# Second cross-attention: value products grouped by three score steps, with six buffers of exponentials

## What was changed

Value products run at steps 1, 4, 7, ... (one step in three) for the three steps that lie four, three and two back, so there are 8 groups of 24 products per batch element where there were 12 groups of 16. There are six buffers of exponentials for four, and ScalarE may write one when the products of six steps back are done. After the last element, three steps' products are left for two. A product of fp32 is two instructions here, so the 8 products of two steps are 16 in the trace.

```diff
@@ cross_attention_1
     LAG = 2
+    JOINED = 3
...
-        p = [n.sb(f"c1_p{j}", [SP_MAX, HALF]) for j in range(4)]
+        p = [n.sb(f"c1_p{j}", [SP_MAX, HALF]) for j in range(2 * JOINED)]
@@ weigh
-                                  p[s % 4][0:r, q * 2 * L:(q + 1) * 2 * L], start=(c == 0), stop=(c == CH - 1))
+                                  p[s % (2 * JOINED)][0:r, q * 2 * L:(q + 1) * 2 * L], start=(c == 0), stop=(c == CH - 1))
@@ batch of TensorE
-                    for back in range(LAG + 1, LAG - 1, -1) if s % 2 else ():
+                    for back in range(LAG + JOINED - 1, LAG - 1, -1) if s % JOINED == 1 else ():
                         if s >= back:
                             weigh(b, u, s - back)
                         elif tail:
...
-            for s in range(NS - LAG, NS):
+            for s in range(NS - JOINED, NS):
                 weigh(B - 1, 1, s)
@@ batch of ScalarE
-                    if not (isinstance(b, int) and b == 0 and s < 4):
-                        act.wait_ge(s_pv, NS * b + s - 3)
+                    if not (isinstance(b, int) and b == 0 and s < 2 * JOINED):
+                        act.wait_ge(s_pv, NS * b + s + 1 - 2 * JOINED)
                     act.wait_ge(s_score, NS * b + s + 1)
                     for a in range(2):
-                        act.activation(p[s % 4][0:r, a * 4 * L:(a + 1) * 4 * L], ring[0:r, (2 * s + a) % RING, 0:4 * L],
+                        act.activation(p[s % (2 * JOINED)][0:r, a * 4 * L:(a + 1) * 4 * L], ring[0:r, (2 * s + a) % RING, 0:4 * L],
                                        ACT.Exp).then_inc(s_exp, 1)
```

## The program it belongs to

```python
def _L1_xattn_ref(x_to, x_from, Wq, bq, Wk, bk, Wv, bv, Wo, bo):
    H, DH = 16, 8
    q = jnp.einsum('btf,hfd->bhtd', x_to, Wq) + bq[None, :, None, :]
    k = jnp.einsum('bsf,hfd->bhsd', x_from, Wk) + bk[None, :, None, :]
    v = jnp.einsum('bsf,hfd->bhsd', x_from, Wv) + bv[None, :, None, :]
    scores = jnp.einsum('bhtd,bhsd->bhts', q, k) / jnp.sqrt(jnp.float32(DH))
    attn = jax.nn.softmax(scores, axis=-1)
    out = jnp.einsum('bhts,bhsd->bhtd', attn, v)
    concat = jnp.transpose(out, (0, 2, 1, 3)).reshape(out.shape[0], out.shape[2], H * DH)
    return concat @ Wo.T + bo
...
x = _layernorm(x + _L1_xattn_ref(x, ctx_1024, ...), axis=-1)
```

## Where the time went without the edit

| what | value |
|---|---|
| median of three runs | 2624.53 us |
| the profiled execution's own time | 2626.1 us |
| its span in the profile | 2624.3 us |
| TensorE products (PE), whole span | 2486.0 us, 95% |
| VectorE (DVE), whole span | 1682.1 us, 64% |
| ScalarE (ACT), whole span | 1341.8 us, 51% |
| value products of this stage | 3072, busy 170.4 us |
| score products of this stage | 768, busy 256.5 us |
| maximum products of this stage | 624, busy 217.3 us |
| reductions of them on VectorE | 624, busy 363.0 us |
| stage 1837 to 2425 us: PE, DVE, ACT busy | 570.66, 438.25, 386.30 of 588 us |

### One profiled run, no edit

How to read it: one execution, slowest core, us unless ns; L and a number is a source line. 1 busy time by engine, 2 the same in 40 slices (tenths; PEclk the granted TensorE clock), 3 DMA queues, 4 the chain that set the end, 5 groups by cost and what they waited for, 6 DMA issues and landing times. The chain is left out here.

```text
span 2624.3 us, 43837 instructions
## 1 busy us (share of the span) xinstructions
PE 2486.0 (95%) x13772; PEld 1820.6 (69%) x13772; DVE 1682.1 (64%) x3282; ACT 1341.8 (51%) x2338; POOL 954.7 (36%) x569
## 2 busy tenths in 40 slices
PE   8989999999999999999999988966999999999898
PEld 8857777777777777777777767853555555555676
DVE  5766665666666656656656658876877787784422
ACT  0255454544554455445544536622666666667554
POOL 1035455545545554555455541203122122211111
PEclk6699999999999999999999988976999999999899
DMA  3030000000000000000000000004333332331000
GB/s 99 1 94 24 1 23 24 23 0 23 23 11 13 23 23 0 23 23 23 0 23 12 0 1 1 0 1 133 80 75 73 90 79 62 85 79 35 1 3 9
DMA packets 24811, 86.39 MB, mean 33 GB/s; under 512 B 8233, under 2 KB 10726, under 8 KB 24070
## 3 DMA queue, kind: packets, MB, share of 16 engines
q1 hardware_dynamic: 24250, 84.98, 12.4%
q10 hardware_dynamic: 432, 0.07, 0.0%
HBM read 48.61 MB, written 0.82 MB: 19 GB/s over the span
## 5 line engine op out<-in xcount | busy, mean ns | idle before, releaser
L975 POOL TENSOR_TENSOR acc<-acc,p 120x800 f32<-120x800 f32 (+1 forms) x320 | 607.9, 1900 | 534.5 <-ACT p L913 526.4
L826 PE MATMUL pvb<-p,ctxN 120*128 120x400 f32 (+1 forms) x1536 | 582.3, 501 | 4.2 <-DVE oraw L1065 3.1
L1052 DVE TENSOR_TENSOR p<-ring,krs 120x800 f32<-120x800 f32 (+1 forms) x384 | 378.6, 988 | 265.8 <-PE ring L816 235.3
L892 ACT ACTIVATE sq<-knb 120x512 f32<-120x512 f32 (+1 forms) x368 | 220.0, 598 | 547.1 <-PE knb L748 331.9
L913 ACT ACTIVATE p<-p,bias 120x800 f32<-120x800 f32 (+1 forms) x384 | 366.9, 957 | 152.6 <-DVE p L1052 151.3
L2163 ACT ACTIVATE c_p<-c_ring 120x400 f32<-120x400 f32 (+1 forms) x768 | 338.8, 504 | 190.3 <-PE c_ring L2078 189.5
L826 PEld LDWEIGHTS pvb<-p,ctxN 120*128 120x128 f32 (+1 forms) x1536 | 289.0, 189 | 149.6 <-issue 4.3
L2275 DVE TENSOR_REDUCE c_mx<-c_aux 128x1 f32<-128x480 f32 (+3 forms) x624 | 363.0, 650 | 8.4 <-PE c_aux L2060 6.9
L814 PE MATMUL ring<-qp_high,ctx_high 128*120 128x400 f32 (+1 forms) x768 | 336.7, 438 | 7.8 <-DVE p L1052 7.8
L2078 PE MATMUL c_ring<-c_qstack,c_kstack 97*120 97x400 f32 (+1 forms) x768 | 256.5, 422 | 10.8 <-DMA c_qstack<-c_neg 7.0
L816 PE MATMUL ring<-qp_high,ctx_low 128*120 128x400 f32 (+1 forms) x768 | 264.7, 345 | 0.0
(11 more groups left out here) (288 smaller groups left out, 3968.6 us busy)
## 6 DMA issues: line engine op xcount, KB each, us to landing
c_kstack<-c_khigh SPq DMA_DIRECT2D x128, 180.5 KB, 3.8
ctx_in<-in_ctxT SPq DMA_DIRECT2D x16, 722.0 KB, 4.1
c_ctxT<-in_ctxT SPq DMA_DIRECT2D x16, 722.0 KB, 4.1
c_kstack<-c_klow SPq DMA_DIRECT2D x64, 180.5 KB, 3.7
ctxN<-in_ctxN SPq DMA_DIRECT2D x16, 720.0 KB
w_up<-in_w_up SPq DMA_DIRECT2D x2, 2048.0 KB
w_down<-in_w_down SPq DMA_DIRECT2D x1, 2048.0 KB
w_down<-in_w_down SPq DMA_DIRECT2D x1, 1024.0 KB
```

Source lines behind the costliest of these rows:

```text
L826: t = pe.matmul(pvb[:, a, 0:4 * L], ctxN[u][0:rows(c), c, :], p[s % 4][0:rows(c), a * 4 * L:(a + 1) * 4 * L], start=(c == 0), stop=(c == C ...
L975: pool.tensor_tensor(acc[half][0:r, :], acc[half][0:r, :], p[s % 4][0:r, :], ALU.add).then_inc(s_acc, 1)
L1052: dve.tensor_tensor(p[s % 4][0:r, :].rearrange("p (a h l) -> p a h l", a=2, h=4), ring[0:r, 2 * (i % 2):2 * (i % 2) + 2, 0:4 * L].rearrang ...
```

## Measured

The kernel now needs 1.6% more time.

The changed kernel took 2671.13 us (median; 2669.66 to 2671.43), the kernel before in the same comparison 2624.81 us. The ratio is 1.0165, 95% interval 1.0144 to 1.0186: 1.65% slower, 46.3 us. The direction was forecast; the size was forecast at 9.5 us, and the time lies outside the range.

The account below looks back on a forecast made before the run. The prediction took VectorE's row maxima to bound the middle of each batch element and TensorE the early steps. It summed 2624.5 + 14 - 3, rounded down for gaps that partly close, to 2634 us, range 2612 to 2648.

Parts of the forecast that it names:

- What limits the middle of an element: Middle of each batch element: VectorE's back-to-back row maxima, 0.57 us each, set the pace; TensorE, three banks away, mostly follows.
- The switch saved: Four of twelve switches into value products removed per batch element, about 0.22 us each, 14 us of TensorE time in all.
- VectorE's wait behind a longer group: Middle: groups longer by 0.30 us make VectorE wait about 0.2 us at four or five groups, 14 us in all.
- slack of 0.09 us: Spare time before VectorE's next reduction behind a group: result at 126.18, reduction due at 126.27 by its average rhythm.
- The early steps: TensorE is the limit there; through step 6 a gain of 0.2 us per batch element, counted as 3 us.
- The border between elements: One step's products move over from the element before: up to step 7, 0.22 us less and about 0.3 us more.
- The rival that TensorE's stream limits throughout: TensorE's stream is the limit everywhere, the 14 us of switches come off whole, 2611 us; chance of faster 0.25.

## Looking back

### Why the direction was right and the size wrong

The main cause of the loss, 46.3 us (2671.13 us after, 2624.81 us before), is that the value products had stood where TensorE would have waited anyway, and in groups just short enough that the engines reading its banks hardly ever ran dry. Grouping three steps gives up both. Groups of three in steps 10 to 19 alone cost 27.9 us (2655.45 for 2627.55 us), groups of three in the other steps alone 16.8 us (2644.30 us), together 44.7 us. The forecast missed by 1.95 us per batch element (2.65 us measured, 0.7 us forecast): 1.05 us lie in steps 7 to 20, where VectorE's waits were forecast too small, and 0.9 us in the steps before, forecast as a gain of 0.2 us. So the direction was right for a reason that holds, with less than half of its size, and the early steps were wrong in sign.

- *What limits the middle of an element.* The prediction said VectorE's row maxima, back to back at 0.57 us, and that TensorE's saving would be worth nothing there. Right: with the maxima taken over half the columns the kernel before fell from 2628.16 to 2605.05 us (ratio 0.9909). But that TensorE mostly follows was too strong. With one maximum product placed inside each group of three, which adds a switch, these steps became 0.25 to 0.41 us longer and the kernel took 2689.32 us, so TensorE is nearly full too. The Trainium skill says in "TensorEngine Tiling (Array Packing)", section "PSUM Bottleneck", that tiling speeds up TensorE and not the emptying of PSUM, which may then be the limit. Here the banks whose emptying sets the pace hold full-array products; the bank of the tiled ones is copied out twice per element, 0.37 us each time, so no run here shows that rule.

- *The switch saved.* Forecast at 0.22 us, and by the traces 0.14 us to leave and about 0.10 us to enter, 0.24 us in all, four times per element: right in size. The Trainium skill says in the same page, section "Key Properties", that changing the tiling mode drains TensorE; the traces fit that, with 0.48, 0.82 and 1.16 us for groups of 8, 16 and 24 instructions, of which 0.14 us doesn't grow with the group.

- *VectorE's wait behind a longer group, the term that was mis-sized.* Forecast: 0.2 us at four or five groups, 0.9 us per element. Measured: the starts of two row maxima around a group lay 0.34 to 0.53 us further apart than 0.57 us, at five groups (steps 7, 10, 13, 16, 19), 2.0 us in all. Two errors of one sign. The group grew by 0.34 us and not 0.30 us, since a step's eight instructions take 0.0425 us each. And there was no slack of 0.09 us to take from it. A reduction starts at the earliest 0.41 us after the start of its product, not 0.38 us, and in the kernel before the reduction behind the group started 0.41 to 0.44 us after its product at six of the seven groups of steps 7 to 19 (the one that the forecast expected at 2126.27 began at 2126.23, 0.43 us after its product at 2125.80). So the slack was 0.00 to 0.03 us, and the whole 0.34 us became waiting: 0.34 us at steps 7, 13 and 19. At steps 16 and 10 it was 0.42 and 0.53 us, since VectorE had less work in hand: the last product before the group started 0.89 and 0.78 us before its own reduction there, and 0.97 us in the three others. Steps 10 to 20 became 1.79 us longer, and 0.54 us with reductions over half the columns.

- *The early steps, the step that failed.* The prediction counted TensorE's work there as a sum and found a gain of 0.2 us through step 6. Measured: 0.71 us lost by then (0.34 in steps 0 to 2, -0.03 in steps 3 to 5, 0.40 in step 6). The count itself holds, but it put the waits that the products had covered at nothing. Steps 3 to 5 carry three steps' products in one group where there were four in two, by 0.34 us per step and 0.24 us per switch 0.58 us less work, and took the same time. Without products in step 3, TensorE stood 0.44 us before a bank that ScalarE and VectorE hadn't finished; in the old order the products covered that. In step 6 its weight loads waited 0.34 us for the values' bank and 0.47 us for the row maximum behind it.

- *The border between elements.* The prediction saw that one step's products move to the next element and netted them against a saved switch. Measured: steps 21 to 23 took 4.45 us for 4.46 us, though one group replaced two (0.58 us less work). From the cast of the negative maxima to the next element's first scores it was 2.67 us after and 2.69 us before: the row's transfer sets that time, and TensorE just idled longer in it. The step's products moved to behind it, where they cost their whole 0.34 us (steps 0 to 2: 6.91 us for 6.57 us).

- *The rival that TensorE's stream limits throughout* (2611 us) is out: even with reductions over half the columns, groups of three were slower than groups of two, 2624.91 us for 2605.05 us. The six buffers alone changed nothing (ratio 0.9995, 0.9984 to 1.0006).

By these prices TensorE's work fell by 4 x 0.24 = 1.0 us per element, and with quick reductions the time still rose by 1.05 us. The 2.0 us between are waits that products had covered: about 0.6 us at the row's transfer, 0.55 us in steps 3 to 5, 0.8 us in steps 6 to 9, 0.1 us in the rest. The 1.6 us on top are VectorE's starvation. This ledger is an estimate from the prices; how the 0.8 us in steps 6 to 9 divide between the waits for the values' bank in step 6 and for the keys' bank in step 9 (0.34 us) isn't shown.

The forecast also left out the last element, which has no maximum products. It lost 3.3 us (24.85 us for 21.51 us), as ScalarE waited 0.53 to 0.72 us for scores behind the groups of three and 0.16 to 0.51 us behind the groups of two, in all 4.8 us for 2.2 us. With reductions over half the columns the loss there is the same (24.83 us for 21.49 us).

### What to carry to other kernels

Before making a block of work longer to save switches, measure how long the engine behind it can live on what is buffered: here three banks held a group of 0.82 us to within 0.03 us, and 0.34 us more cost 0.34 to 0.53 us each time. An estimate of the slack from an average rhythm isn't enough for that; look at when the waiting operation really started after its product, against the least such distance in the trace. Count a saving only in stretches where the engine is not about to run into a wait; work that stands between a product and the return of its bank, or in the shadow of a transfer, is free where it is and costs its full price anywhere else. A busy share of nearly 100% on two engines at once (19.91 and 19.18 of 20 us) was the warning here: neither had room, and every order tried with groups of three lost time.

### What was not expected

The two halves of the change added up to the hundredth of a microsecond (1.62 + 1.02 us against 2.65 us per element), although they share one pipeline. And the product just behind a group is nearly free to place: a group with one maximum product behind it let the scores start 0.86 us after the group's start (median, kernel before), where 0.82 us is the group alone, although two maximum products in a row are 0.20 to 0.21 us apart. The scores' pair was then 0.08 us slower itself (0.55 us to the next product for 0.46 us), so the maximum product cost 0.12 us there and not 0.20 us.
